# Attention masks of twice the width, TensorE's two halves four steps apart, results written over the inputs

### Which function is being tuned?

```python
# first block: 16 heads of 32
seq = (x @ W_seq).reshape(N, H, DH)
scores = score1[:, :, None] + score2[:, None, :]        # one number per row, one per column
scores = leaky_relu(scores, 0.2) + (1.0 - adj)[None] * MASK_VAL
hidden = einsum('hij,jhd->ihd', softmax(scores), seq).reshape(N, D_IN)
# third block: 8 heads of 64
e = leaky_relu(e_src[:, :, None] + e_dst[:, None, :], 0.2)
h = einsum('hnm,hmd->hnd', softmax(where(adj > 0, e, NEG)), Wh)
```

### What was edited?

Masks, steep ReLUs and differences become twice as wide (2048 and 1024), so that one of them serves two target blocks, `half` 0 and 1. TensorE's half 1 runs `BEHIND_B` = 4 steps behind half 0. The mask ring has again 8 places, of twice the bytes, in the buffer which the results took before; the results are written over the inputs `seq`. `steepz` has 2 places in the first attention and 4 in the second, the score lines 2. The results of the pair before are taken at steps 3 and 5. The second attention makes adj minus mask at seven steps of 16 in place of five. The stages in between swap the buffers A and B.

```diff
-RELUS = 4
+LINES = 2
+BEHIND_B = 4
+RESULTS = (RING - 1 - BEHIND_B, RING + 1 - BEHIND_B)
-OTHERS = 2
-SCALED = {2: (10, 11), 4: (12, 32)}
-FIRSTS = {2: (16, 17), 4: (19, 39)}
-RESTS = {2: (17, 18), 4: (21, 41)}
-SECONDS = {2: (23, 24), 4: (28, 48)}
-THIRDS = {2: (24, 25), 4: (30, 50)}
-MINUSES = {2: (30, 31), 4: (37, 57)}
+OTHERS = 4
+SCALED = {1: (5, 6), 2: (6, 9)}
+FIRSTS = {1: (8, 9), 2: (11, 14)}
+RESTS = {1: (9, 10), 2: (12, 15)}
+SECONDS = {1: (11, 12), 2: (17, 20)}
+THIRDS = {1: (12, 13), 2: (18, 21)}
+MINUSES = {1: (14, 15), 2: (23, 26)}
...
-        CI = IB * P
+        NP = NC // 2
+        CI = 2 * IB * P
...
-            mask = self.sb(st, "mask", [P, RING, CI], BF16)
-            steepz = self.sb(st, "steepz", [P, RELUS, CI], BF16)
+            spare16 = spare.bitcast(BF16)
+            mask = spare16[:, 0:RING * CI].rearrange("p (r n) -> p r n", r=RING)
+            steepz = self.sb(st, "steepz", [P, relus, CI], BF16)
...
                         for j in range(NT):
-                            made(h, c, j)
+                            made(h, p, j)
                             if j - 1 in other_at:
-                                opposite(h, c, j - 1)
-                            if j == RING + 1 and q >= 1:
-                                results((q - 1) // NC, (q - 1) % NC)
+                                opposite(h, p, j - 1)
+                            if q >= 1 and j in RESULTS:
+                                results((q - 1) // NP, 2 * ((q - 1) % NP) + RESULTS.index(j))
...
+                            for k in range(NT + BEHIND_B):
+                                if k == 0 and (not first or q >= 1):
+                                    pe.wait_ge(acc_free, 2 * (h0 * NP + q) - 1)
...
+                                if k < NT:
+                                    block_rows(h0, u, p, 0, k)
+                                if k == BEHIND_B and (not first or q >= 1):
+                                    pe.wait_ge(acc_free, 2 * (h0 * NP + q))
+                                if k >= BEHIND_B:
+                                    block_rows(h0, u, p, 1, k - BEHIND_B)
...
-                b.attention_stage(16, 32, 8, [1, 2, 3, 4, 5, 6, 7, 9, 10, 11, 12, 13, 14, 15], [], natA, natB, g)
+                b.attention_stage(16, 32, 8, 2, [1, 2, 3, 4, 5, 6, 7, 9, 10, 11, 12, 13, 14, 15], [], natA, B, g)
...
-                b.attention_stage(8, 64, 4, [1, 2, 3, 5, 6, 7, 9, 10, 11, 13, 14, 15], [1, 4, 7, 10, 13], natA, natB, g, adj_in)
+                b.attention_stage(8, 64, 4, 4, [1, 2, 3, 5, 6, 7, 9, 10, 11, 13, 14, 15], [1, 3, 5, 7, 9, 11, 13], natB, A, g, adj_in)
```

More of the change, by code:

```diff
@@ L489, in _, with attention_stage @@
                     sequence(t)
-    def attention_stage(self, H, DH, IB, relu_tiles, other_tiles, seq, hid, g, adj_in=None):
+    def attention_stage(self, H, DH, IB, relus, relu_tiles, other_tiles, seq, spare, g, adj_in=None):
         nc = self.nc
@@ L496, in attention_stage @@
         NC = NT // IB
-        CI = IB * P
+        NP = NC // 2
+        CI = 2 * IB * P
         TB = 512 // (2 * W)
-        SH = NC * NT
+        SH = NP * NT
         RK = len(relu_tiles)
@@ L504, in attention_stage @@
         other_at = {j: k for k, j in enumerate(other_tiles)}
-        assert NT - 1 not in other_at
-        assert IB == 4 * TB and (2 * NC) % 4 == 0
+        assert NT - 1 not in other_at and 0 not in other_at
+        assert IB == 4 * TB and (2 * SH) % RING == 0 and (2 * NP * RK) % relus == 0 and (2 * NP * OK) % OTHERS == 0
+        assert (RING + (OTHERS if OK else 0)) * CI <= 2 * NT * D
         with self.open() as st:
-            s1b = self.sb(st, "s1b", [P, 4, CI])
-            mask = self.sb(st, "mask", [P, RING, CI], BF16)
-            steepz = self.sb(st, "steepz", [P, RELUS, CI], BF16)
-            other = self.sb(st, "other", [P, OTHERS, CI], BF16) if OK else None
+            s1b = self.sb(st, "s1b", [P, LINES, CI])
+            spare16 = spare.bitcast(BF16)
+            mask = spare16[:, 0:RING * CI].rearrange("p (r n) -> p r n", r=RING)
+            other = spare16[:, RING * CI:(RING + OTHERS) * CI].rearrange("p (r n) -> p r n", r=OTHERS) if OK else None
+            steepz = self.sb(st, "steepz", [P, relus, CI], BF16)
             V = self.sb(st, "V", [P, 2, NT, 3, W], BF16)
@@ L519, in attention_stage @@
             acc = self.ps(st, "acc", [P, 2, 4, 512])
-            s1b_in = [self.sem(st, f"s1b_in{q}") for q in range(4)]
+            s1b_in = [self.sem(st, f"s1b_in{q}") for q in range(LINES)]
             thr_ready = self.sem(st, "thr_ready")
@@ L561, in body @@
                     for u in range(2):
[L562 to L568, removed]
+                        for p in range(NP):
+                            q = u * NP + p
+                            if not first or q >= LINES:
+                                sp.wait_ge(mask_ready, h0 * SH + (q - LINES + 1) * NT)
+                            sp.dma_start(s1b[:, q % LINES, :],
+                                         g.sT_dram[bass.ds(h0 + u, 1), p * CI:(p + 1) * CI]
                                          .rearrange("o n -> (o n)").partition_broadcast(P)
-                                         ).then_inc(s1b_in[q % 4], 16)
+                                         ).then_inc(s1b_in[q % LINES], 16)
                 pairs(sp, body)
@@ L592, in next_columns @@
                     for half in range(2):
-                        if at == FIRSTS[NC][half]:
+                        if at == FIRSTS[NP][half]:
                             first(h0, u, half)
-                        if at == SECONDS[NC][half]:
+                        if at == SECONDS[NP][half]:
                             second(h0, u, half)
-                        if at == MINUSES[NC][half]:
+                        if at == MINUSES[NP][half]:
                             minus(h0, u, half)
@@ L602, in body @@
                         act.wait_ge(thr_ready, h0 + u + 1)
-                        for c in range(NC):
-                            q = u * NC + c
-                            act.wait_ge(s1b_in[q % 4], h0 * (NC * 4) + 16 * (q // 4 + 1))
+                        for p in range(NP):
+                            q = u * NP + p
+                            act.wait_ge(s1b_in[q % LINES], h0 * (NP * 16 // LINES) + 16 * (q // LINES + 1))
                             for j in range(NT):
                                 if not end or u == 0:
-                                    next_columns(h0, u, c * NT + j)
+                                    next_columns(h0, u, p * NT + j)
                                 if j not in relu_at:
@@ L611, in body @@
                                 m = q * RK + relu_at[j]
-                                if not start or m >= RELUS:
-                                    back = m - RELUS
+                                if not start or m >= relus:
+                                    back = m - relus
                                     n = (back // RK) * NT + relu_tiles[back % RK]
                                     act.wait_ge(mask_ready, h0 * SH + n + 1)
-                                act.activation(steepz[:, m % RELUS, :], s1b[:, q % 4, :], ACT.Relu,
+                                act.activation(steepz[:, m % relus, :], s1b[:, q % LINES, :], ACT.Relu,
                                                bias=thr_h[:, u, 1, j:j + 1], scale=STEEP
@@ L674, in results, with made @@
                     link(dve.reciprocal(rec[:, :], num[:, :, DH]))
-                    link(dve.tensor_tensor(hid[:, c * IB:(c + 1) * IB, h * DH:(h + 1) * DH], num[:, :, 0:DH],
+                    link(dve.tensor_tensor(seq[:, c * IB:(c + 1) * IB, h * DH:(h + 1) * DH], num[:, :, 0:DH],
                                            rec[:, :].unsqueeze(2).to_broadcast([P, IB, DH]), ALU.mult))
-                def made(h, c, j):
-                    q = h * NC + c
+                def made(h, p, j):
+                    q = h * NP + p
                     n = q * NT + j
@@ L683, in made @@
                     out = mask[:, j % RING, :]
-                    adj = self.adjT[:, j, c * CI:(c + 1) * CI]
+                    adj = self.adjT[:, j, p * CI:(p + 1) * CI]
                     if j in relu_at:
@@ L687, in made, with opposite @@
                         dve.wait_ge(relu_ready, m + 1)
-                        dve.tensor_tensor(out, steepz[:, m % RELUS, :], adj, ALU.min).then_inc(mask_ready, 1)
+                        dve.tensor_tensor(out, steepz[:, m % relus, :], adj, ALU.min).then_inc(mask_ready, 1)
                     else:
-                        dve.scalar_tensor_tensor(out, s1b[:, q % 4, :], thr_h[:, h % 2, 0, j:j + 1], adj,
+                        dve.scalar_tensor_tensor(out, s1b[:, q % LINES, :], thr_h[:, h % 2, 0, j:j + 1], adj,
                                                  ALU.is_gt, ALU.mult).then_inc(mask_ready, 1)
-                def opposite(h, c, j):
-                    q = h * NC + c
+                def opposite(h, p, j):
```

(87 more changed lines are left out.)

### What does the profiler show before the change?

The page is one execution under the profiler, slowest core; times in us unless marked ns, Lnnn a source line. Parts: engine busy times, 40 slices in busy tenths (PEclk is TensorE's granted clock), DMA queues, the critical chain, the costliest instruction groups (busy, mean ns, idle before and its releaser), DMA issues. The chain is left out here.

```text
span 4231.8 us, 55617 instructions
## 1 busy us (share of the span) xinstructions
PE 3549.8 (84%) x20136; PEld 2063.0 (49%) x20136; DVE 3449.7 (82%) x5556; ACT 2704.9 (64%) x3204; POOL 1435.8 (34%) x1417
## 2 busy tenths in 40 slices
PE   6889989879788848688888789899998967888887
PEld 3689989534343424243443344577774422333333
DVE  4688888669999996699999926699984079999996
ACT  3698888469888885598888742466653344444442
POOL 0344300017778785399978922000001000000000
PEclk9999999989998969899999899999998988888888
DMA  4611100211110100511101025000002121111110
GB/s 149 252 32 27 32 27 22 85 46 50 44 45 23 35 20 23 172 40 38 33 23 35 23 85 196 20 19 22 19 9 90 54 85 40 45 50 45 45 45 15
DMA packets 160244, 228.80 MB, mean 54 GB/s; under 512 B 85137, under 2 KB 96288, under 8 KB 154672
## 3 DMA queue, kind: packets, MB, share of 16 engines
q1 hardware_dynamic: 148592, 191.33, 13.9%
q0 software_dynamic: 11376, 33.76, 2.2%
HBM read 158.48 MB, written 66.47 MB: 53 GB/s over the span
## 5 line engine op out<-in xcount | busy, mean ns | idle before, releaser
L1734 DVE SCALAR_TENSOR_TENSOR junk<-expd,mid 128x2048 bf16<-128x2048 f32 x440 | 1036.3, 2355 | 13.8
L617 ACT ACTIVATE steepz<-s1b,thr_h 128x1024 bf16<-128x1024 f32 (+1 forms) x832 | 729.4, 940 | 254.3 <-DVE mask L688 242.5
L771 PE MATMUL acc<-V,mask 128*128 128x198 bf16 (+1 forms) x5504 | 742.1, 273 | 73.8 <-DVE mask L688 43.8
L1634 ACT ACTIVATE junk_s<-expd,nmid 128x2048 bf16<-128x2048 f32 x264 | 529.3, 2005 | 127.2 <-POOL nmid L1694 113.7
L771 PEld LDWEIGHTS acc<-V,mask 128*128 128x128 bf16 x5504 | 478.2, 99 | 131.3 <-DVE mask L688 48.9
L1637 ACT ACTIVATE junk_s<-expd,nmid 128x2048 bf16<-128x2048 f32 x264 | 528.5, 2002 | 0.0
L688 DVE TENSOR_TENSOR mask<-steepz,adjT 128x1024 bf16<-128x1024 bf16 (+1 forms) x832 | 446.0, 564 | 59.1 <-ACT steepz L617 34.5
L2179 PE MATMUL psS<-KT,qs 64*128 64x512 f32 x1024 | 365.1, 724 | 131.6 <-DVE m L2292 126.7
L778 PE MATMUL acc<-V,adjT 128*128 128x99 bf16 (+1 forms) x5504 | 451.4, 220 | 0.0
L778 PEld LDWEIGHTS acc<-V,adjT 128*128 128x128 bf16 x5504 | 367.6, 99 | 49.3 <-issue 0.7
L1506 PE MATMUL psX<-parts,block 128*128 128x512 bf16 x1536 | 366.1, 395 | 10.0 <-DMA block<-adj_dram 10.0
(11 more groups left out here) (306 smaller groups left out, 5786.4 us busy)
## 6 DMA issues: line engine op xcount, KB each, us to landing
rows<-in_adj_dram SPq DMA_DIRECT2D x32, 1024.0 KB, 5.3
s1b<-sT_dram SPq DMA_DIRECT2D x32, 512.0 KB, 3.6
block<-adj_dram SPq DMA_DIRECT2D x32, 512.0 KB, 4.4
adj_dram<-adjT POOLq DMA_DIRECT2D x4, 2048.0 KB, 21.0
rel_table<-zeros POOLq DMA_DIRECT2D x64, 128.0 KB, 20.4
y_dram<-yo SPq DMA_DIRECT2D x32, 256.0 KB, 2.0
step_dram<-xo SPq DMA_DIRECT2D x32, 256.0 KB, 2.0
A<-step_dram SPq DMA_DIRECT2D x8, 1024.0 KB, 13.5
```

Source lines behind the costliest of these rows:

```text
L617: act.activation(steepz[:, m % RELUS, :], s1b[:, q % 4, :], ACT.Relu, bias=thr_h[:, u, 1, j:j + 1], scale=STEEP).then_inc(relu_ready, 1)
L771: mm = pe.matmul(acc[:, c % 2, i // TB, o:o + 2 * W], mask[:, j % RING, tile(i)], V[:, u, j, 0:2, :].rearrange("p s w -> p (s w)"), start= ...
L1634: act.activation(junk_s[:, 0, :], expd[:, slot[i], :], ACT.Relu, bias=col(nmid, i), accum_out=col(above, i)).then_inc(sums_ready, 1)
L1734: link(dve.scalar_tensor_tensor(junk[:, :], e, col(mid, i), e, ALU.is_gt, ALU.mult, accum_out=col(mass, i)))
```

### How long did it take before?

| what | value |
|---|---|
| time, median of 3 runs | 4235.85 us (4231.6 to 4236.33) |
| the profiled execution's own time, and its span | 4233.54 us, 4231.8 us |
| busy over the span: PE, DVE, ACT | 84%, 82%, 64% |
| first attention: first mask starts, last results end | 157.5 us, about 769.6 us |
| second attention: first mask starts, last reductions start | 2696 us, 3168.5 us |
| from 200 to 740 us and on: granted TensorE clock | 0.96 (200 to 780 us) |
| from 2750 to 3100 us: PE busy, DVE busy, clock | 345.9 us, 334.1 us of 350 us, 1.00 |
| steep ReLU (L617), one, 128x512 and 128x1024 | 712 ns, 1136 ns |
| mask from it (L688), one, 128x512 and 128x1024 | 419 ns, 688 ns |
| mask in one operation (L690), one, 128x512 and 128x1024 | 746 ns, 1280 ns |
| adj minus mask (L700), one, 128x512 | 419 ns |
| 316 masks of L688 (12 a block) in the window 2740 to 3120 us | 14.4 us a block |
| first attention, TensorE: 8 matmuls of 198 and 8 of 99 columns (one step), start to start | 1.04 us |

### Did it help?

Slower: a run takes 1.4% more time than it did.

| | before | after |
|---|---|---|
| time | 4236.09 us (median of 4) | 4293.94 us (median of 4, 4293.03 to 4295.8) |
| ratio to before | | 1.0137, 95% interval 1.0122 to 1.0152 |
| span of the profiled execution | 4231.8 us | 4291.3 us |
| first attention: first mask starts to last result | 612.0 us | 624.2 us |
| second attention: the same | 475.3 us | 521.2 us |

58 us slower. In the two profiled executions, 12.2 us of the 59.5 us lie in the first attention and 45.9 us in the second; the stages before, between and behind them differ by 1.4 us in sum.

A forecast was written before the change was run, and what follows sets the result against it. It followed three engines through a first-attention head and took the second attention as TensorE's, with stalls behind VectorE. 4235.85 + 12 + 25 = 4273 us, put at 4264 us for slack, range 4205 to 4300.

The forecast's parts named there:

- forecast +12 us: First attention: a head goes to 38.2 us, +0.8 us for each of 15 heads, +12 us in all.
- The extrapolated saving per wide operation: First attention, one operation of 2048 for two of 1024: 0.07 us saved per mask, 0.18 us per steep ReLU.
- forecast 43 us and "some more": Second attention: TensorE stalls about 2.7 us for each of 16 pairs, 43 us, plus some for the next head's columns.
- TensorE's matmuls would take 20 us less: Second attention: two more difference steps in 16 take a block from 14.4 to 13.8 us, 20 us in 32 blocks.
- Net +25 us: Second attention: 43 us of stall and some more with the next head's columns, less 20 us of TensorE work, +25 us.
- The sum came to 4273 us: Whole kernel: 4235.85 us before, plus 12 us in the first attention and 25 us in the second.
- slack that no row showed: Whole kernel: some slack was said to be left out of both followed stalls, so 4273 became 4264 us.
- 33.4 us for 32 times 1.04: First attention: TensorE's need in one head, against the 37.4 us that the head takes.
- 13.8 us a block: Second attention: TensorE's time for a block after two more difference steps in 16, from 14.4 us.
- 2.7 us for 12.7 less 10.1: Second attention: stall per pair, VectorE's 12.7 us between half 0's end and step 5's difference against TensorE's 10.1 us.
- strongest way to faster: Both attentions: VectorE runs ahead, two results hide; head about 35 us, pair 27.5 us, kernel about 4180 us; faster by over 0.2%: 0.23.

### Why the forecast had the direction right and the size half

**The measured outcome and its cause.** The kernel became 58 us slower (4236.09 to 4293.94 us). The main cause is a burst of VectorE's work at the boundary of two pairs of target blocks (one row of 16 masks now serves a pair): two whole results, 3.9 us each, two masks apart, in front of masks and differences (adj minus mask) that TensorE needs. In the second attention TensorE, which had run with 9.8 us without work in 475 us, stood without work for 59.2 us in 521. With only the last four operations of each result moved to steps 7 and 11 (the same work, another order) the second attention took 475.1 us, as before the change, the first 600.2 in place of 624.2, and the kernel 4228.79 us: all 58 us were gone, and some 7 to 10 us more. The second buffer for the sums that this order needs was added with it and not tried alone; only VectorE writes and reads the sums.

**The first attention, forecast +12 us, measured +12.2: the mechanism right, the number in part luck.** The forecast followed the three engines through a head: ScalarE, with places for two steep ReLUs, would idle while VectorE takes the results of both halves and the next columns, and VectorE would wait for it afterwards; 38.2 us a head in place of 37.4. The trace shows that: ScalarE idle for 2.66, 2.17 and 1.17 us around the results, and then waits of 0.9 to 1.4 us of VectorE for ScalarE. Both sizes were low: the heads average 38.1 us before and 38.7 after. 14 heads gave 8.6 us, the first head 2.7 us less, and 6.3 us came from the end of the stage, for which the forecast had no term. The extrapolated saving per wide operation held: a mask of 2048 took 1.22 us, and 1.13 us from start to start in a row, against 2 x 0.60 us, so that each merged pair of masks saves 0.07 us. "Vector Engine (DVE) Microarchitecture Reference" of the Trainium skill (section 5.2) gives, for streams of 4-byte elements, about 75 ns per instruction after queue overlap as the fixed cost. The trace agrees for these bf16 masks: two masks of 512 took 0.75 us and one 0.42, so 0.33 to 0.34 us start to start, and twice that less the 0.60 us at 1024 leaves about 0.07.

**The stall in the second attention, forecast 43 us and "some more", measured 49.** The forecast counted 12.7 us of VectorE's work against 10.1 us of TensorE's stock of masks, 2.7 us for each of 16 pairs. There are 15 boundaries with results. Where the first pair of a head follows, TensorE waits 2.9 us; where the second follows, 3.8 us in seven heads, since an operation of 1.24 us on the columns of the next head stands right behind the second result. That is about 50 us. A wait of 3.7 us in the first pair, behind the columns that VectorE makes there in one row, comes on top, and about 5 us of waits of the kernel before have gone. With the last column operation moved three steps on, the kernel took 14.7 us less.

**The step that failed: TensorE's matmuls would take 20 us less, so "Net +25 us".** The sum set 20 us of shorter matmuls against the stall and put at nothing what a stall does to the matmuls around it. The seven differences do shorten them: steps of 1.00 and 0.67 us make 27.4 us a pair, as a pair at full clock measured, or 438 us for 16, against 459 before. But TensorE was busy for 462.0 us, against 465.5 before: 3.5 us less, not 20. Over what the full clock gives, the changed kernel lost 24 us and the kernel before 6, a difference of 18 us that the sum lacked.

About 11 of these 18 us are the clock. After seven of its waits (six of 2.83 us, one of 3.72) it fell to 1.2 GHz for about three microseconds, four matmuls of 390 columns taking 1.51 us in place of 0.83, and two steps 3.66 us in place of 2.0: 7 x 1.6 = 11 us. The mean granted clock says the same: 0.97 over 521 us is some 30 us at half clock, 0.99 over 475 us some 8 to 10 us, and half of the difference is 10 to 11 us. The run with the one column operation moved bears it out: its waits there were 1.68 us, the clock stayed at full from the second pair on, and TensorE's busy time fell by 9.6 us with the same matmuls. The other 7 us are for the most part overlap that is lost at every wait; this is an estimate. A group of four matmuls of 195 columns is recorded with 0.50 us, and without a wait the next one starts after 0.34 us. TensorE waited 38 times in the stage in place of 5, and 33 x 0.16 to 0.2 is 5 to 7 us.

So +25 should have been +46: 49 us of stall and 18 us of slower or separated matmuls, less 21 us of shorter ones.

**The last step down was wrong too.** The sum came to 4273 us and was cut to 4264 for slack that no row showed. The mistake of the forecast was to leave out a cost, so rounding should not have gone toward less. Small slips in its terms (33.4 us for 32 times 1.04, 13.8 us a block where its own steps make 13.7, 2.7 us for 12.7 less 10.1) change the total by under 3 us. Its strongest way to faster, that the results hide and a head takes 35 us, did not occur in any kernel that ran: with the results finished later a head of the first attention took 37.0 us.

**What stays open.** That results finished in one piece but one step earlier gave 15 us in the first attention and nothing in the second was seen and not followed further: the direction for the first fits ScalarE's store, but no run isolates it, and no kernel gave the steep ReLUs back their four places. Five differences in place of seven took 11 us off, part of it by a shorter burst and part by less work for VectorE; the run does not separate the two. With the results finished later the second attention only comes back to its old length: 17 us less of busy time for TensorE, 17 us more without work, and no run removed these remaining waits.

### What carries over to other kernels?

When two consumers are put behind one producer, add up what the producer does in one row between two hand-overs, and set it against the stock in the ring, in microseconds, at the fastest point of the consumer; the mean load of both engines says nothing of it. Of an operation that frees a resource, put only the part that frees it there, and the rest where the ring is full: here that order was worth 65 us. For a TensorE that had hardly waited before, price a new stall with what it does to the matmuls around it, half clock behind it and lost overlap in front of it, and not by its length only. And take the time of a head from many heads: the one read here was 0.7 us under the average, as much as the change that was looked for.

### What did the runs show of the hardware?

- TensorE's clock fell to half after a gap of 2.83 us which a gap of 0.97 us had preceded by some 3.5 us, and came back about 3 us later. It did so in six of seven like places; in the seventh, gaps of 0.98 and 2.85 us, it stayed at full, so in these traces the length of the gap alone does not decide. After gaps of 0.98 and 1.68 us in the same places it stayed at full. In another kernel 1.42 and 1.73 us in close succession were followed by slow matmuls. In the second attention the clock cost about 11 us against 49 us of added waiting.
- With the same matmuls, TensorE was busy for 462.0 us where these stretches at half clock occurred seven times and for 452.4 us where the waits of 2.83 us had been shortened to 1.68 and the clock fell in the first pair alone.
- A kernel in which every engine was busy for less time (TensorE 3539.4 us against 3549.8, VectorE 3426.4 against 3449.7, ScalarE 2630.6 against 2704.9) was 58 us slower.
